# Values in 32-column products beside the sums, and projection pieces in three of four steps

## What was changed

In every fourth step (n % 4 == 3) the values are made by four products of 32 columns instead of two of 64, next to the eight sums of 32 columns, and that step has no piece of projection. The 20 units are cut into four pieces instead of six, which stand in the other three steps of each four, so a unit spans 5 1/3 steps. The norm product, bilinear product, rotation and copies are moved to the pieces of the new numbering, on TensorE and VectorE alike.

```diff
 # TensorE: piece
-                        proj(p, which, c, (0, 1, 2, 4, 5, 6)[o], (1, 2, 4, 5, 6, 8)[o])
+                        proj(p, which, c, 2 * o, 2 * o + 2)
                     else:
-                        proj_v(p, k - 12, (0, 5, 10, 16, 21, 26)[o], (5, 10, 16, 21, 26, 32)[o])
-                    if o == 2 and 1 <= k <= 8:
+                        proj_v(p, k - 12, 8 * o, 8 * o + 8)
+                    if o == 1 and 1 <= k <= 8:
                         norm(p, "k", k - 1)
-                    if o == 2 and 11 <= k <= 14:
+                    if o == 1 and 11 <= k <= 14:
                         norm(p, "q", k - 11)
-                    if o == 4 and 10 <= k <= 13:
+                    if o == 2 and 10 <= k <= 13:
                         bilinear(p, k - 10)
 # TensorE: values
-                    for hp in range(2):
-                        r = e.matmul(pb[4][hp * 64:hp * 64 + 64, :],
-                                     a_v[p % 2][:, j * 128 + hp * 64:j * 128 + hp * 64 + 64],
-                                     a_p[:, (n % NP) * 1024 + hp * 512:(n % NP) * 1024 + hp * 512 + 512],
+                    w = 32 if n % 4 == 3 else 64
+                    for q in range(128 // w):
+                        c0 = (n % NP) * 1024 + (q * w // 64) * 512
+                        r = e.matmul(pb[4][q * w:q * w + w, :],
+                                     a_v[p % 2][:, j * 128 + q * w:j * 128 + q * w + w],
+                                     a_p[:, c0:c0 + 512],
                                      start=(j == 0), stop=(j == 31))
 # step loops of TensorE and VectorE
-                    p, k, o = n // 128 + 1, n % 128 // 6, n % 128 % 6
-                    if p < NPAIR and k < 20:
+                    p, u = n // 128 + 1, n % 128 // 4 * 3 + n % 4
+                    k, o = u // 4, u % 4
+                    if p < NPAIR and n % 4 < 3 and k < 20:
                         piece(p, k, o)
 # VectorE: piece
-                    if o == 2 and 1 <= k <= 8:
+                    if o == 1 and 1 <= k <= 8:
                         norm_out(p, "k", k - 1)
-                    if o == 2 and 11 <= k <= 14:
+                    if o == 1 and 11 <= k <= 14:
                         norm_out(p, "q", k - 11)
-                    if o == 3 and 1 <= k <= 12:
+                    if o == 2 and 1 <= k <= 12:
                         rope(p, "k" if k <= 8 else "q", k - 1 if k <= 8 else k - 9)
-                    if o == 4 and 10 <= k <= 13:
+                    if o == 2 and 10 <= k <= 13:
                         q_out(p, k - 10)
-                    if o == 5:
+                    if o == 3:
```

## The program it belongs to

```python
q, k, v = heads(xn @ Wq), heads(k of xn @ Wkv), heads(v of xn @ Wkv)   # 64 wide
q = apply_rotary(q, cos, sin) * DHEAD ** -0.5
k = apply_rotary(k, cos, sin)
kt = einsum('bhnd,hde->bhne', k, W_bilinear)
attn = softmax(einsum('bhid,bhjd->bhij', q, kt))
out = einsum('bhij,bhjd->bhid', attn, v) @ Wo
```

## Baseline

| what | before |
| --- | --- |
| time, median of 3 | 2634.18 us |
| profiled execution: time, span of the slowest core | 2642.18 us, 2640.6 us |
| TensorE, ScalarE, VectorE busy | 2093.3, 1326.5, 825.6 us |
| 200 to 1500 us: TensorE idle until VectorE's squares (line 550) or copies (line 575) | 59.0 us in 20 waits, 31.7 us in 7 |
| VectorE's rotation idle until the partner rows' DMA, 200 to 1500 us | 270.5 us in 75 waits |
| 900 to 1100 us: steps, TensorE and ScalarE busy, granted clock | 158, 183.49 us, 164.24 us, 0.97 |

### Profiler output for the unedited kernel

One profiled execution on the slowest core, in us unless ns is written; L12 is line 12 of the kernel. 1 busy time (PEld: TensorE's weight loads), 2 busy tenths in 40 slices (PEclk: granted clock), 3 DMA queues, 4 the chain that ended last, 5 costly groups with the idle time before them and its releaser, 6 DMA issues. The chain is left out here.

```text
span 2640.6 us, 46607 instructions; the slowest of 8 cores (2610.2 to 2640.6 us)
## 1 busy us (share of the span) xinstructions
PE 2093.3 (79%) x17625; PEld 994.1 (38%) x17625; DVE 825.6 (31%) x1840; ACT 1326.5 (50%) x1498; POOL 452.3 (17%) x445
## 2 busy tenths in 40 slices
PE   2445898898798989988989867542888888989896
PEld 1222233242332423324233223222555555656553
DVE  4343343534434444344443114550111111111111
ACT  2324678797687877977879962111111212222221
POOL 2000010100001001000000000133343444444431
PEclk9677899999899999989999987656899999999998
DMA  7222223334242332423323343199999999999994
GB/s 201 73 72 43 55 57 69 63 59 83 44 81 57 62 73 61 81 49 62 68 62 65 65 86 138 17 88 221 293 290 277 295 296 284 301 297 291 295 300 102
DMA packets 74794, 361.31 MB, mean 137 GB/s; under 512 B 15416, under 2 KB 28328, under 8 KB 48560
## 3 DMA queue, kind: packets, MB, share of 16 engines
q0 software_dynamic: 44048, 305.64, 45.1%
q1 hardware_dynamic: 30528, 52.68, 8.9%
HBM read 384.74 MB, written 104.28 MB: 185 GB/s over the span
## 5 line engine op out<-in xcount | busy, mean ns | idle before, releaser
L509 ACT ACTIVATE arena<-PB,arena 128x1024 bf16<-128x1024 f32 x1024 | 1071.9, 1114 | 268.5 <-PE PB L422 243.6
L1092 ACT ACTIVATE arena<-PB,arena 128x256 bf16<-128x256 f32 x368 | 152.7, 472 | 693.5 <-PE PB L1034 624.7
L422 PE MATMUL PB<-arena 64*128 64x512 bf16 x2048 | 410.2, 396 | 40.0 <-ACT arena L509 32.6
L433 PE MATMUL PB<-arena 128*64 128x512 bf16 x2048 | 426.4, 413 | 9.9 <-DVE arena L642 7.8
L1034 PE MATMUL PB<-arena 128*128 128x256 bf16 x2944 | 336.8, 276 | 19.7 <-issue 15.6
L1014 PE MATMUL PB<-arena 128*128 128x512 bf16 x1472 | 345.7, 396 | 0.0
L1034 PEld LDWEIGHTS PB<-arena 128*128 128x128 bf16 x2944 | 290.6, 99 | 67.1 <-issue 26.2
L345 PE MATMUL PB<-arena 128*64 128x512 bf16 x1536 | 278.5, 417 | 33.4 <-DVE arena L575 31.7
L422 PEld LDWEIGHTS PB<-arena 64*128 64x128 bf16 x2048 | 104.2, 93 | 324.3 <-issue 297.0
L1014 PEld LDWEIGHTS PB<-arena 128*128 128x128 bf16 x1472 | 148.0, 102 | 178.4 <-issue 27.3
L433 PEld LDWEIGHTS PB<-arena 128*64 128x64 bf16 x2048 | 113.4, 107 | 252.1 <-issue 252.1
(11 more groups left out here) (134 smaller groups left out, 1526.9 us busy)
## 6 DMA issues: line engine op xcount, KB each, us to landing
w1b<-w1t POOLq DMA_DIRECT2D x32, 1024.0 KB, 8.0
w2b<-w2t POOLq DMA_DIRECT2D x32, 1024.0 KB, 8.0
arena<-x_roll SPq DMA_DIRECT2D x48, 512.0 KB, 8.3
arena<-arena SPq DMA_DIRECT2D x384, 32.0 KB, 1.9
out<-arena SPq DMA_DIRECT2D x16, 512.0 KB
arena<-wp POOLq DMA_DIRECT2D x8, 768.0 KB, 8.7
x2d<-arena SPq DMA_DIRECT2D x16, 256.0 KB, 5.3
arena<-wo POOLq DMA_DIRECT2D x1, 2048.0 KB, 19.9
```

What stands on the lines that cost most here:

```text
L422: r = e.matmul(pb[(n % 2) * 2 + hp], a_k[p % 2][hp * 64:(hp + 1) * 64, j * 128:(j + 1) * 128], a_q[p % 2][hp * 64:(hp + 1) * 64, c * 512:( ...
L433: r = e.matmul(pb[4][hp * 64:hp * 64 + 64, :], a_v[p % 2][:, j * 128 + hp * 64:j * 128 + hp * 64 + 64], a_p[:, (n % NP) * 1024 + hp * 512: ...
L509: e.activation(out=a_p[:, (n % NP) * 1024:(n % NP + 1) * 1024], in_=PB[:, (n % 2) * 1024:(n % 2 + 1) * 1024], func=AF.Exp, bias=s_bias[:, ...
L1092: r = e.activation(out=e_h[t % 2][:, hf * TS:(hf + 1) * TS], in_=pb[(8 * t + n) % 3][:, hh * TS:(hh + 1) * TS], func=AF.Relu, bias=e_b1[t ...
```

## Timing with the edit

Run time went up by 1.9%.

The kernel after takes 2689.99 us (median of 10 runs; before 2635.39 us in as many). The ratio of the times is 1.0193, 95% interval 1.0176 to 1.021: about 50 us slower. Executions in which one die ran at a lowered clock, three of these ten, are left out of all ratios here (the other seven took 2679.51 to 2695.08 us), so the run with the 32-column values alone stands on two and has no interval.

A forecast was written before the change was run, and what follows sets the result against it. TensorE was taken to set the pace through the first seven pairs' attention steps, ScalarE close behind. From 2634 us, 26 us saved and 10 us of net stalls added gave 2618 us, range 2592 to 2648 us.

The forecast's parts named there:

- What TensorE's own work saves: In the first seven pairs' attention steps, four steps take 4.40 us instead of 4.48; seven pairs give back 26 us.
- The pace of steps without a piece: Steps without projection run at ScalarE's pace, 1.01 us each; 5.3 groups of four per pair instead of 2.
- the stalls: Norm product waits behind late partner transfers; with shorter units each late transfer costs about 1 us more; 10 us net charged.
- spares some: Weight conversions always meet the same place of a unit, which saves some stall time; no separate size given.
- The way named for the other side: Late transfers set the key and query stage; stalls nearly double, plus 45 us against 26, 2653 us; slower given 0.25.

## Review

### Why the prediction was wrong

The forecast was 2618 us, 2592 to 2648; 2690 us were measured.

- What TensorE's own work saves was sized rightly. The forecast gave 4.40 instead of 4.48 us for four steps and 3.7 us a pair. The fourth step takes 1.08 us and the others 1.09 us. Where nothing disturbs it the whole pair bears this out: the shortest time that each of its 32 groups of four steps took (from start to start of ScalarE's exponentials, over four kernels of either order: as it was, and with the conversions, the rotation, or rotation and scaling moved) adds up to 147.7 us in the old order and 144.1 us in the new one, 3.6 us less. With the 32-column values alone a pair takes 166.9 instead of 168.7 us.
- The pace of steps without a piece was right as well: ScalarE takes 1.01 us a step, and the last chunk of a pair fell from 35.4 to 34.0 us.
- The step that failed is the stalls: "I charge 10 us net". In six pairs alone TensorE waits for VectorE 134.1 us instead of 86.5, 47.6 us more, and its granted clock falls from 0.96 to 0.93, a cost for which the forecast had no term. That the conversions meet the same place of a unit, which "spares some", no run bears out: the wait for the squares alone grew from 41.9 to 71.8 us.
- The way named for the other side, that late transfers and not TensorE set the length of the key and query stage, is near what happened, but it was given too small a price, 2653 us, and the transfers are not all of it: with the weight conversions moved out of this stage in both orders, the new one is still about 26 us behind, give or take some 20.

The main cause of the 50 us is the new order of the pieces, in the key and query stage. With the new order alone and the values back in 64 columns the kernel took 2679 us, within 0.7 us as slow in each chunk of 32 steps as the whole change. A unit there ends after 5.3 steps, when TensorE has 6.2 us of work for it, while VectorE's loop of copy, partner transfer, rotation and next copy takes about 5.8 us even when the transfer lands in time. In the old order TensorE had 7.05 us. So late transfers, reciprocals and chunk copies, which the old order partly took up, land on TensorE. The first two chunks of a pair, where keys and queries are projected, grew from 86.0 to 101.4 us although TensorE's own work in them is about 74 us in either order; the last two won 8.1 us back, and seven pairs of 7.2 us are the loss.

How much of it is the loop, the runs tell only in part. When the rotation was moved behind the next copy, in both orders, TensorE's waits for the squares were gone and the kernel took 2576 us in the new order and 2525 us in the old one. Either had won about 109 us, so the place of the rotation was dear in both, and the gap of 50 us between them stood. When GpSimd's scaling of weights, which now held up a rotation at a chunk's end, was moved out of the stage too, the gap in the first two chunks was 6.5 us instead of 15.4, and in the whole time about 25 us. What stays then is not the loop. In six pairs TensorE waits 23.3 us at 24 chunk ends, nearly all of it at the first two of each pair, because six units now fill a chunk exactly and the accumulator's copy stands behind a unit's copy and rotation, and 9.1 us ahead of the bilinear product; 22.7 us it waits for ScalarE, where steps have no piece, and for 44 us it runs at 1.2 GHz, which the old order does nowhere on its slowest core. That these shares add up the same way in the kernel as changed was not shown, since the two moves also shift the other waits, and no run moved the scaling or the chunk ends alone.

Room for some of the units is no cure. When the first six key units got eight steps and nothing else changed, the kernel took 2661 us, but TensorE still waited for VectorE 125.3 us in six pairs instead of 134.1; most of the gain is 18.1 us less of waiting for ScalarE.

That late transfers behind the weight conversions were the whole difference, as was thought first, is refuted: with the conversions out of the stage the old order's first two chunks took 74.5 us, TensorE's own work, and the new order's 86.6 us.

### What to carry to other kernels

Before work is packed into fewer steps, the loop that another engine goes through for each unit (here copy, transfer, rotation, copy, 5.8 us) is to be laid beside the new time of a unit; here a saving of 3.6 us a pair on the pacing engine ended as a loss of 7.2 us where that loop had little room left. A new period should also be checked against the other periods of the kernel: six units in 32 steps put a chunk's end behind a unit's end. Such a loop may be cut by order alone: the copy ahead of the rotation that waits for a DMA took about 109 us from either order here.

### What the hardware showed that was not expected

GpSimd's scaling (128x3072, 5.31 us) held a VectorE product of two SBUF operands that started 0.04 us later: 5.55 us instead of 0.42. The Trainium skill, SBUF — State Buffer, section SBUF: two separate sides, says that of GpSimd and a VectorE instruction with two SBUF inputs the one that starts first holds a shared port for the whole instruction; the trace agrees, with those 5.55 us. With the rotation behind the next copy in the new order, this cost TensorE 6.5 us at a chunk's end in five of six pairs; in the old order the same scaling held the squares of a query unit for about 2.9 us in five, and TensorE's 19.5 us of waits ahead of the bilinear product went when the scaling was moved.

Moving the conversions into the value stage did not shorten the whole kernel, though it took nearly all waits out of the old order's first two chunks: on the slowest core the fourth chunk grew from 35.4 to 46.3 us. In the six pairs of that core TensorE stood idle for 47.6 us ahead of scores and value products without a releaser that the profile shows. Why the value stage suffers on some cores is left open.
